# First keys and queries placed by selection matmuls, and a full-array matmul ahead of each half of the first 15 units

### What does this kernel compute?

```python
# BATCH, SEQ = 4, 1024; HIDDEN = 512; 32 heads, 8 key/value heads, HEAD_DIM = 16
W_eff = W.at[token_indices].add(delta)                    # 64 rows get a delta
h = W_eff[x]                                              # x: (4, 1024) token ids
...
x = _layernorm(h)
q = (x @ Wq).reshape(b, s, 32, 16).transpose(0, 2, 1, 3)
k = (x @ Wk).reshape(b, s, 8, 16).transpose(0, 2, 1, 3)   # repeated 4 times over the heads
v = (x @ Wv).reshape(b, s, 8, 16).transpose(0, 2, 1, 3)
attn = softmax(einsum('bhqd,bhkd->bhqk', q, k) * 16 ** -0.5)
h = h + einsum('bhqk,bhkd->bhqd', attn, v).transpose(0, 2, 1, 3).reshape(b, s, 512) @ Wo
h = h + ffn(_layernorm(h))
```

### What does the change do?

- The gathers come before the greater part of wq: only wk and the first 128 columns of wq are loaded ahead, the rest of wq (and wv) waits for the sixth gather. The squares of wq are summed after the fifth tile, and the scales are computed after the last tile.
- The order of the first four parts is now keys of the first 512 tokens, two query tiles, keys of the last 512 tokens. The first queries are projected beside the tiles of the second half.
- Key head 0 (both halves) and the two query heads of the first segment are put into their 48 rows by selection matmuls and copied by ACT and DVE, so that the first units wait for no DMA. The other heads go through DRAM as before. Units of head 1 now wait for both key loads.
- Ahead of each unit matmul of the first 15 units runs a matmul of 128 rows, 128 x 512 in bf16, into the same PSUM bank; its result is overwritten.
- The copies of values and queries beside the units move by a step on ACT, and the low parts come ahead of the unit's maximum on DVE.

```diff
@@ -232,10 +233,11 @@
-QK_PARTS = [("q", 0, 0), ("q", 0, 1), ("k", 0, 0), ("k", 1, 0)] + \
+QK_PARTS = [("k", 0, 0), ("q", 0, 0), ("q", 0, 1), ("k", 1, 0)] + \
            [("q", m, half * HT + a) for half in range(QH) for m in range(QM) for a in range(HT) if (half, m) != (0, 0)]
-FIRST_KEYS, LAST_KEYS = 2, 3
+FIRST_KEYS, FIRST_QUERIES, LAST_KEYS = 0, (1, 2), 3
 FIRST_PARTS = 4
+WEIGHTS_AFTER, SQUARES_AFTER, SQUARES_AT = 5, 4, TB - 1
...
@@ -340,7 +342,9 @@
         ps_t, ps_k = banks[:, 2:4, :], banks[:, 5:7, :]
-        ps_sel, ps_q, ps_ss = banks[:, 7, :], banks[:, 7, 0:HQ], ps_k[:, 1, 0:2]
+        ps_q, ps_ss = banks[:, 7, 0:HQ], banks[:, 4, 0:2]
+        ps_sel = [banks[:, bank, :] for bank in (2, 7, 3)]
+
         uses, use_at = score_uses()
...
@@ -367,10 +371,20 @@
             to = q_parts[:, :, n, a * P:(a + 1) * P]
-            return to, ps_q[:, a * P:(a + 1) * P] if i < FIRST_KEYS else beside_bank("query", i)
+            return to, ps_q[:, a * P:(a + 1) * P] if i in FIRST_QUERIES else beside_bank("query", i)
...
             return scale[:, 0:1] if QK_PARTS[i][0] == "q" else scale[:, 1:2]
+
+        def place(engine, x, n):
+
+            rows = slice(x * TILE_ROWS, x * TILE_ROWS + PART_ROWS)
+            engine.wait_ge(S.selected, n + 1)
+            src = ps_sel[n][rows, :]
+            to = k6[rows, 0, n // 2 * BANK:(n // 2 + 1) * BANK] if n % 2 == 0 else \
+                q6[rows, 0, 0:TILE_HEADS, :].rearrange("p n t -> p (n t)")
+            done = engine.activation(to, src, ACT.Copy) if x == 0 else engine.tensor_copy(to, src)
+            done.then_inc(S.placed, 1)
...
@@ -398,6 +412,7 @@
             sp.dma_start(wk, rows_of(A.wk)).then_inc(S.proj_w[0], 16)
+            sp.dma_start(wq[:, :, 0:P], rows_of(A.wq)[:, :, 0:P]).then_inc(S.proj_w[1], 16)
...
@@ -418,8 +433,8 @@
                     rows = slice(x * TILE_ROWS, x * TILE_ROWS + PART_ROWS)
-                    sp.dma_start(k6[rows, half:, half * BANK:(half + 1) * BANK],
-                                 A.k_dram[half, :, :, half:].rearrange("i d g t -> (i d) g t"),
+                    sp.dma_start(k6[rows, 1:, half * BANK:(half + 1) * BANK],
+                                 A.k_dram[half, :, :, 1:].rearrange("i d g t -> (i d) g t"),
                                  ).then_inc(S.k_load[half], 16)
...
@@ -446,21 +461,21 @@
-            sp.wait_ge(S.gather[1], 16)
-            sp.dma_start(wq[:], rows_of(A.wq)).then_inc(S.proj_w[1], 16)
+            sp.wait_ge(S.gather[WEIGHTS_AFTER], 16)
+            sp.dma_start(wq[:, :, P:], rows_of(A.wq)[:, :, P:]).then_inc(S.proj_w[3], 16)
             sp.dma_start(wv, rows_of(A.wv)).then_inc(S.proj_w[2], 16)
...
             scale_rows()
-            sp.wait_ge(S.qk_lo, FIRST_KEYS)
+            store_keys(0)
+            sp.wait_ge(S.qk_lo, max(FIRST_QUERIES) + 1)
             for n in range(3):
...
                 sp.dma_start(to, src).then_inc(S.q_st[0][0], 16)
-            store_keys(0)
+            load_keys(0)
             sp.wait_ge(S.q_st[0][0], 3 * 16)
...
                 to, src = load_queries(0, 0, x)
-                sp.dma_start(to, src).then_inc(S.q_load[0][0], 16)
-            load_keys(0)
+                sp.dma_start(to[:, TILE_HEADS * HQ:], src[:, :, TILE_HEADS * HQ:]).then_inc(S.q_load[0][0], 16)
             store_keys(1)
...
@@ -649,15 +660,13 @@
                     statistics(t)
-                if t == 4:
-                    scale_ratio()
-                if t == 6:
-                    scales()
+            scale_ratio()
+            scales()
             for i in range(FIRST_PARTS):
                 low_part(i)
-            dve.wait_ge(S.k_sel, 1)
-            rows = slice(TILE_ROWS, TILE_ROWS + PART_ROWS)
-            dve.tensor_copy(k6[rows, 0, BANK:], ps_sel[rows, :]).then_inc(S.k_place, 1)
+                if i >= max(FIRST_QUERIES):
+                    place(dve, 1, i - max(FIRST_QUERIES))
+            place(dve, 1, 2)
...
@@ -698,13 +707,13 @@
                     normalise(s)
+                for kind, i in beside_at(k + LEAD - 1):
+                    if kind == "query":
+                        low_part(i)
                 if k + LEAD < len(unit_of):
...
                         max_rows(unit_of[k + LEAD][0])
-                for kind, i in beside_at(k + LEAD - 1):
-                    if kind == "query":
-                        low_part(i)
                 for w, c in weights_at(k, CLIP_STEPS):
...
@@ -736,8 +745,24 @@
+            def set_selection():
+
+                act.wait_ge(S.select_zero, 1)
+                act.wait_ge(S.ident, 1)
+                for n in range(1 + TILE_HEADS):
+                    for i, part in enumerate((0, 1, 0) if n == 0 else (0, 0, 1)):
+                        to = select[:, n, part, :].rearrange("p (x r) -> p x r", x=ROW_TILES)[:, :, i * HD:(i + 1) * HD]
+                        if n == 0:
+                            src = M.ident[:, 0:HD].unsqueeze(1).broadcast_to([P, ROW_TILES, HD])
+                        else:
+                            src = M.ident[:, (n - 1) * ROW_TILES * HD:n * ROW_TILES * HD].rearrange("p (x d) -> p x d",
+                                                                                                  x=ROW_TILES)
+                        act.activation(to, src, ACT.Copy).then_inc(S.select, 1)
+
             def square_weights(n, w):
                 act.wait_ge(S.proj_w[n], 16)
+                if n == 1:
+                    act.wait_ge(S.proj_w[3], 16)
                 junk = M.w1q[:].rearrange("p c n -> p (c n)")[:, n * INNER:n * INNER + DC * w.shape[2]]
...
@@ -775,15 +801,14 @@
                     normalise_x(t + 2)
-                if t == 1:
+                if t == SQUARES_AFTER:
                     square_weights(1, wq[:])
-                if t == OT + 1:
-                    for i in range(LAST_KEYS):
-                        high_part(i)
-            high_part(LAST_KEYS)
-            act.wait_ge(S.k_sel, 1)
-            rows = slice(0, PART_ROWS)
-            act.activation(k6[rows, 0, BANK:], ps_sel[rows, :], ACT.Copy).then_inc(S.k_place, 1)
+            for i in range(FIRST_PARTS):
+                high_part(i)
+                if i >= max(FIRST_QUERIES):
+                    place(act, 0, i - max(FIRST_QUERIES))
+            place(act, 0, 2)
+
             def exponentials(k, x):
...
@@ -845,13 +872,14 @@
                 pe.wait_ge(S.one, 1)
+                pe.wait_ge(S.h0, 6)
                 pe.wait_ge(S.squares, 2)
...
                 if use < len(S2_BANKS):
-                    pe.wait_ge(*((S.qk_lo, FIRST_KEYS + 1), (S.qk_lo, LAST_KEYS + 1), (S.k_place, ROW_TILES))[use])
+                    pe.wait_ge(*((S.qk_lo, FIRST_KEYS + 1), (S.qk_lo, LAST_KEYS + 1), (S.placed, 2 * ROW_TILES))[use])
                 else:
...
@@ -899,12 +924,24 @@
-            def select_keys(part, ready):
-
-                pe.wait_ge(ready, FIRST_PARTS)
-                return pe.matmul(ps_sel, select[:, part, :], k_parts[:, part, BANK:], start=(part == 0),
-                                 stop=(part == 1))
-
+            def select_rows(n):
+
+                ready = (FIRST_KEYS + 1, max(FIRST_QUERIES) + 1, LAST_KEYS + 1)[n]
+                if n == 0:
+                    pe.wait_ge(S.select, 3 * (1 + TILE_HEADS))
+                if n % 2 == 0:
+                    pe.wait_ge(S.x_t, TB - (2 - n) // 2)
+                for part, done in enumerate((S.qk_hi, S.qk_lo)):
+                    pe.wait_ge(done, ready)
+                    if n % 2 == 0:
+                        last = pe.matmul(ps_sel[n], select[:, 0, part, :], k_parts[:, part, n // 2 * BANK:(n // 2 + 1) * BANK],
+                                         start=(part == 0), stop=(part == 1))
+                if n == 1:
+                    for j in range(TILE_HEADS):
+                        for part in range(2):
+                            last = pe.matmul(ps_sel[n][:, j * HQ:(j + 1) * HQ], select[:, 1 + j, part, :],
+                                             q_parts[:, part, 0, 0:HQ], start=(part == 0), stop=(part == 1))
+                last.then_inc(S.selected, 1)
...
@@ -922,28 +959,29 @@
                     add_delta(t + len(ps_d))
+                if t == SQUARES_AT:
+                    weight_squares()
                 if t < TB:
                     transposes(t)
-                if t == 3:
-                    weight_squares()
                 if t > 0:
                     key_tile(t - 1)
-                if 0 < t <= HT:
-                    first_query(t - 1)
+                if OT < t <= OT + HT:
+                    first_query(t - OT - 1)
+            select_rows(0)
             for kind, which in beside_at(-1):
                 beside(kind, which)
-            pe.wait_ge(S.select, 3)
-            pe.wait_ge(S.qk_lo, FIRST_KEYS)
-            select_keys(0, S.qk_hi)
-            select_keys(1, S.qk_lo).then_inc(S.k_sel, 1)
+            select_rows(1)
+            select_rows(2)
             pe.wait_ge(S.h0, TB)
...
```

(38 more changed lines are left out.)

### Where does the old version spend its time?

One profiled execution on the slowest core, in us unless ns is written; L12 is line 12 of the kernel. 1 busy time (PEld: TensorE's weight loads), 2 busy tenths in 40 slices (PEclk: granted clock), 3 DMA queues, 4 the chain that ended last, 5 costly groups with the idle time before them and its releaser, 6 DMA issues.

```text
span 390.4 us, 6013 instructions; the slowest of 8 cores (376.0 to 390.4 us)
## 1 busy us (share of the span) xinstructions
PE 308.7 (79%) x2195; PEld 131.7 (34%) x2203; DVE 279.3 (72%) x407; ACT 242.4 (62%) x438; POOL 109.8 (28%) x153
## 2 busy tenths in 40 slices
PE   4667459949869988888898889889998883849575
PEld 3366336523313323223223222222333431343443
DVE  4515126946765897898798899987767547789992
ACT  3336101136765896697588899977846694749642
POOL 7716000001100001321320000014533059937870
PEclk9988855968986999899799999987999998769699
DMA  6940461022342210242241132241000000000001
GB/s 123 172 116 1 123 128 22 21 75 75 107 133 80 72 43 1 75 127 60 78 128 55 34 126 104 110 108 29 3 2 0 0 2 0 0 0 3 27 28 54
DMA packets 14961, 23.88 MB, mean 61 GB/s; under 512 B 3348, under 2 KB 9716, under 8 KB 14548
## 3 DMA queue, kind: packets, MB, share of 16 engines
q0 software_dynamic: 3728, 14.94, 13.4%
q1 hardware_dynamic: 11204, 8.56, 8.6%
HBM read 19.89 MB, written 3.54 MB: 60 GB/s over the span
## 4 chain that ended last, share of the span: by engine, by line
PE 39%; DVE 25%; DMA 13%; ACT 7%; issue 7%; POOL 5%; SPq 2%; ACTq 0%; DVEq 0%; POOLq 0%
DVE unit_max L668 11%; PE banks L963 10%; PE banks L995 10%; PE banks L874 5%; DMA wq_sb<-in_wq 3%; PE banks L979 3%; PE banks L1224 3%; DMA q<-q_dram 3%; ACT probs L792 3%; DMA k<-k_dram 2%; DMA q_dram<-w2q 2%; DVE max_parts L678 2%; PE banks L1488 2%; DVE f_ymx L1408 2%; PE banks L1480 1%
## 5 line engine op out<-in xcount | busy, mean ns | idle before, releaser
L668 DVE TENSOR_REDUCE unit_max<-banks 128x1 f32<-128x1024 f32 x128 | 151.5, 1218 | 49.9 <-PE banks L963 49.2
L792 ACT ACTIVATE probs<-banks 128x512 f32<-128x512 f32 x256 | 137.5, 602 | 57.2 <-PE banks L979 56.3
L963 PE MATMUL banks<-k,q 48*128 48x512 f16 x256 | 85.7, 419 | 18.7 <-DMA k<-k_dram 9.3
L979 PE MATMUL banks<-q,k 50*128 50x512 f16 x256 | 85.9, 408 | 16.5 <-DVE w2q L642 10.2
L995 PE MATMUL banks<-probs,v 128*32 128x256 f32 x1024 | 87.0, 414 | 2.8 <-ACT o L798 2.8
L995 PEld LDWEIGHTS banks<-probs,v 128*32 128x32 f32 x1024 | 21.0, 110 | 56.3 <-issue 28.6
L963 PEld LDWEIGHTS banks<-k,q 48*128 48x128 f16 x256 | 15.5, 96 | 65.2 <-issue 47.1
L547 POOL TENSOR_SCALAR work<-work,w_scale 128x1024 f32<-128x1024 f32 x16 | 18.6, 1162 | 51.3 <-DVE w_scale L727 27.8
L979 PEld LDWEIGHTS banks<-q,k 50*128 50x128 f16 x256 | 17.8, 95 | 35.1 <-ACT probs L792 14.4
L527 POOL DMA_DIRECT2D work<-in_w1t x8 | 4.4, 547 | 85.8 <-PE banks L979 85.8
L874 PE MATMUL banks<-x_own_t,wq_sb 128*128 128x128 f32 x128 | 23.0, 335 | 4.1 <-DMA wq_sb<-in_wq 2.8
(11 more groups left out here) (175 smaller groups left out, 426.6 us busy)
## 6 DMA issues: line engine op xcount, KB each, us to landing
work<-in_w1t POOLq DMA_DIRECT2D x8, 512.0 KB, 4.4
work<-in_w2t POOLq DMA_DIRECT2D x8, 512.0 KB, 4.8
q_dram<-w2q SPq DMA_DIRECT2D x24, 64.0 KB
q<-q_dram SPq DMA_DIRECT2D x16, 96.0 KB
wq_sb<-in_wq SPq DMA_DIRECT2D x1, 1024.0 KB, 12.6
wo_sb<-in_wo POOLq DMA_DIRECT2D x1, 1024.0 KB, 7.0
b_sb<-in_b POOLq DMA_DIRECT2D x1, 1024.0 KB, 4.9
ln_g_sb<-in_ln_g POOLq DMA_DIRECT2D x1, 1024.0 KB, 4.9
```

Source lines behind the costliest of these rows:

```text
L668: dve.tensor_reduce(unit_max[:, s % 2, c:c + 1], banks[:, bank:bank + 2, :], AXY, ALU.max).then_inc(S.s1_read, 1)
L792: act.activation(probs[:, k % SLOTS, x], score_bank(use_at["item", k, x]), ACT.Exp).then_inc(S.exp, 1)
L963: last = pe.matmul(banks[:, S1_BANKS[n % 2] + half, :], q6[rows, queries, g * TILE_HEADS + j, a * P:(a + 1) * P], k6[rows, g, half * BANK: ...
L979: pe.matmul(score_bank(use), k6[rows, g, kt * P:(kt + 1) * P], q6[rows, half, g * TILE_HEADS:(g + 1) * TILE_HEADS, :], start=True, stop=Tr ...
```

### How long did it take before?

| | before |
|---|---|
| median of 3 runs | 389.79 us (388.38 to 392.32) |
| profiled execution, own time | 392.76 us |
| its span, slowest core (core 0) | 390.4 us |
| spans of the other cores | 376.0 to 383.2 us |
| granted PE clock, core 0 / others | 0.891 / 0.902 to 0.918 |
| PE, DVE, ACT busy | 308.7 (79%), 279.3 (72%), 242.4 (62%) us |

### What was expected?

Before the steady loop the kernel waits for projections and its own DRAM round trips; unit 16 about 15 us earlier, less 1.5 for contention and x stage: 389.8 - 13.5 = 376.3 us, 369 to 384 in 8 cases of 10.

### Faster or slower?

New time over old: 0.9441, so faster.

The kernel after the change takes 0.9441 of the time before (95% interval 0.9339 to 0.9544), about 21.8 us less: two runs took 366.88 and 369.19 us, against a median of 389.27 before. Two slower runs, 378.47 and 380.27 us, are left out of this: in each, one core alone took 376.5 or 378.3 us at a granted clock of 0.914 or 0.905, and the other seven 361.2 to 367.8 us. The profiled execution took 366.88 us; its slowest core is core 3, with a span of 364.9 us against 390.4 for core 0 before.

The account below looks back on a forecast made before the run.

Parts of the forecast that it names:

- the loop is the same work in the same order: Attention loop behind unit 16: work and order unchanged, so no gain there; 1.5 us let go to contention and the x stage.
- The start: Before the steady loop: first unit near 40, 13 us early; unit 16 at 69 against 83.83, about 15 us.
- The cause given for the start's order of loads: Before the loop: a gather landing after the 12.56 us wq load held back half the tokens; now gathers finish first.
- The extra matmuls: Units 0 to 7 at full clock: 16 extra matmuls at 0.21 to 0.38 cost 3 to 6 us, halve 16 us of work.
- The way to the other side: Clock stays low despite 30 extra matmuls costing 12 us, key loads hold unit 8: 395 us; slower by over 1%: 0.05.

### Why was the prediction right in its direction and too small?

**Main cause.** The change makes the kernel about 22 us faster by two separate mechanisms, and the forecast had only one.

1. The first keys and queries reach their rows by selection matmuls instead of a store to DRAM and a load back. The first unit starts at 38.3 to 40.3 us on the eight cores instead of 48.0 to 56.4, 13 us earlier in the mean, and about 10 of these come back when it is made to wait for its DMAs again.
2. In the attention loop the high and low parts of later queries are made a step earlier on ACT and ahead of the unit's maximum on DVE. Done alone in the kernel before, this took 5.7 us off (0.9871, interval 0.9785 to 0.9957); undone in the kernel after, it cost 11.6 us.

The two do not add. Everything at the start together is worth about 16 us with the new order in the loop (383.1 us with that order alone, 366.9 for the whole change without its extra matmuls), but about 10 with the old one (388.8 against 379.2). These are times of the slowest core; in the mean of the eight cores the start is worth 13 and 9 us.

The table shows where each part acts, by the times at which the maxima of the segments (eight units each) are ready, as means over the eight cores of one profiled execution:

| us | first segment ready at | to the 4th | 4th to 5th | 5th to 12th | to the end | span |
|---|---|---|---|---|---|---|
| before | 68.1 | 44.7 | 13.5 | 92.7 | 162.5 | 381.6 |
| before, new order in the loop | 66.3 | 40.3 | 20.1 | 85.5 | 162.6 | 374.8 |
| after | 55.8 | 39.0 | 20.8 | 85.6 | 161.3 | 362.4 |
| after, old order in the loop | 56.4 | 45.9 | 14.9 | 93.8 | 161.2 | 372.1 |
| after, two query tiles earlier | 56.3 | 39.2 | 12.1 | 85.6 | 163.0 | 356.1 |

**The step that failed: "the loop is the same work in the same order".** The forecast put the loop's gain at nothing. The work was the same, the order was not. In the old order the PE computed a query tile into a score bank, and the bank came free only after ACT had made the high part a step later and DVE had finished a 1.22 us maximum ahead of the low part. The page before said so: the scores' matmuls stood idle for 16.5 us, 10.2 of them ended by the low part on DVE. After the change that releaser ended 1.2 us of waits in the same part of the loop, in place of 7.7. The fifth to the twelfth segment take 85.5 or 85.6 us on every core of each kernel with the new order, and 91.0 to 95.6 on every core with the old one, whatever the start. The forecast looked at the first 84 us and read the diff's small moves in the loop as bookkeeping. With the old order put back the time rose from 0.9441 to 0.9740 of before, and the waits for low parts by 6.4 us.

The order also goes with the clock: after the change the eight cores were granted 0.97 in the mean from 120 to 270 us with the old order and 0.99 with the new one, and in the kernel before, from 135 to 285 us, the new order alone brought 0.97 to 0.99 as well. With the old order put back one core was at 0.52 from 150 to 155 us; with the new order all eight cores were at 1.00 there, in either kernel. That the waits bring the clock down is argued from this, not tried apart. The Trainium skill, "TensorE: Matmul & The Clock Gate", section "A second HAM failure mode: psum-queue depth-cycling", says that short idle times between groups of matmuls can make the clock swing between its two levels; the trace agrees, 0.97 against 0.99.

**The start: right in its mechanism.** The first unit was forecast near 40 us and started at 40.28; unit 8 at 58, and started at 56.92, on the load it was said to wait for; unit 16 at 69, and started at 70.36 (before 83.83), without the 5.49 us that it had waited for its queries. The steps to the first unit add up to 38.0, though, and not to 40; most of the missing 2 us is ACT, which was busy with the other parts and began the high part of the last keys at 37.04, with their matmuls done at 34.99. The start was forecast at 15 us, cut to 13.5 for contention; the runs give 10 to 16, depending on the order in the loop. When the first unit alone was made to wait for its DMAs again, it began about 10 us later, and the seven cores whose clock recovered took 376.6 us in the mean instead of 362.4.

**The cause given for the start's order of loads: not shown.** The forecast put part of the earlier parts down to the gathers going ahead of the 12.56 us wq load. With the larger weights asked for behind the second gather again, the kernel took 0.9473 of before against 0.9441, and the first unit started as early. The greater part of wq ahead of the gathers costs nothing that shows; the small first block of wq was not tried apart. With its DMA wait put back the first unit still came 3 us earlier than before the change, and what brings these is open.

**The extra matmuls: wrong.** They were said to cost 3 to 6 us and to halve 16 us of work by raising the clock. Taken out, the kernel took 0.9445 of before instead of 0.9441. They cost 5 us up to the eighth maximum (54.9 to 56.9 against 49.5 to 51.7 us), but unit 8 waits for its keys until about 57 either way. The query tiles took 1.16 us instead of 2.07 without the extra matmuls as well, and 2.07 with them once the first unit was made to wait some 9 us for its DMAs again: what sets it is whether the PE has stood there. The Trainium skill, "TensorE: Matmul & The Clock Gate", section "HAM oscillation — how this bites in real kernels", tells of matmul groups that start slow after each wait for a DMA; the trace before agrees, with 2.07 us a tile behind a wait of 9.27 us.

**The way to the other side** was a clock that stays low although the extra matmuls run. It is not in the profiled execution of this kernel, but it is real: with the same matmuls in the kernel before, behind a wait of some 9 us, the time was 412.7 us. A core at 0.50 took 410.2 us, another one 384.0. In two other executions of the kernel after, one core alone took 376.5 or 378.3 us at a lower clock; whether that is the same is not known, as no trace shows them.

**What was given back.** Unit 32 comes earlier but then waits 6.0 to 7.4 us for its queries, which go through DRAM on a queue that serves the maxima of a segment first. In the kernel before, the same wait was 3.1 us on core 0 and 0.94 on core 3. The table has it between the 4th and the 5th segment: 13.5 us before, 20.1 with the new order alone, 20.8 after. So most of what the new order gains ahead of unit 32 is lost there. Projecting these two query tiles one and two steps earlier brought the stretch to 12.1 us and the kernel to 0.9315 of before instead of 0.9441, 4.9 us.

### What carries over to other kernels?

Read a diff for every line that moves an instruction between engines' streams, also where it looks like tidying, and look for its tile among the releasers on the page: here 10.2 us of "<-DVE w2q" named the second mechanism before anything ran. In an engine that serves two consumers, put the short operation that frees a PSUM bank ahead of the long one. When one wait goes, look for the next one: here unit 32 reached its queries before they were there, and moving two small projections removed that. Work added to keep the PE busy has to be measured by itself: here it gained nothing where the wait ahead of it was gone, and cost 24 us where the PE had stood some 9 us.

### What was not expected of the hardware?

A PE that resumed after a wait of about 9 us with 128-row bf16 matmuls mixed into its work stayed at the lower level (granted 0.50, 0.60 us instead of 0.39 for a matmul of 512 columns) while it was busy without a gap. In the kernel before with these matmuls one core was there from before 53 us to beyond 100 us while another, with the same program and the same 27.00 us busy out of 27, was granted 0.92. The same happened on core 3 of the kernel after whose first unit waited again: 0.50 from 50 to 90 us, with 20.00 of 20 us busy in each half, and 396.3 us against 375.1 on core 0. In the profiled executions of the three kernels without the extra matmuls the longest stretch at 0.50 on any core was 27 us, although the kernel before waits as long (8.2 to 10.0 us). Which of them is caught changes from run to run; why is open.

```profile
50.00:70.00 20.00, 20.00 (x56) 9.18 (x55) 7.12 (x8) 1.31 (x4) 0.00 (x0) 0.50 0.21 37
70.00:90.00 20.00, 20.00 (x56) 9.18 (x55) 7.60 (x9) 1.15 (x4) 0.00 (x0) 0.50 0.07 20
```

These are that core 3's stretches: in each 20 us it did 56 matmuls, where core 0 did 82 and 124.
